# FFN's first layer: 12 of 16 column groups by Strassen's method on whole numbers, and x1 to DRAM and back for all tiles

### Which function is being tuned?

```python
def _act_quant(x, bits=8):
    qb = float(2 ** (bits - 1) - 1)
    scale = qb / jnp.clip(jnp.max(jnp.abs(x), axis=-1, keepdims=True), EPS, None)
    return jnp.clip(jnp.round(x * scale), -qb, qb) / scale
def _weight_quant(w):
    s = jnp.clip(jnp.mean(jnp.abs(w)), EPS, None)
    return jnp.clip(jnp.round(w / s), -1.0, 1.0) * s
def _bitlinear(x, w, bits=8):
    return jnp.einsum('bsi,oi->bso', _act_quant(x, bits), _weight_quant(w))

x = _layernorm(x + attention(x))                # x1
h = _bitlinear(x, w_up)                         # 2048 -> 4096
h = jnp.square(jax.nn.relu(h))
x = _layernorm(x + _bitlinear(h, w_down))       # 4096 -> 2048
```

### What does the change do?

Two column blocks make a group: with the 1024 rows and 2048 inputs it is a product of 2x2 quarters, of 64 matmuls. Groups 0, 1, 14 and 15 stay as they were. Groups 2 to 13 take 7 quarter products of 8 matmuls each. GpSimd forms sums of the weight quarters (4 operations of 128x512 for a piece, in float16) and once for all groups sums of the rows' quarters (4 operations of 128x1024 for a pair of tiles). Products 1, 6, 7 and 4 add up in one PSUM bank, with ScalarE copying the partial sums out between them; VectorE adds three of the copies to other products, and then takes maximum and square as before. The sums of rows take the place of x1's tiles 0 to 3, so all eight tiles go to DRAM and back. The ring has three buffers in place of four after the attention, and six float16 weight buffers stand in place of eight. The order of the weights in a piece is changed on the host, and the loads of the second layer's first pieces are placed anew among the other work.

```diff
-    _s = _p % 5 if _p < N5 else (0, 1, 2, 5)[(_p - N5) % 4]
+    _s = _p % 5 if _p < N5 else (_p - N5) % 3
...
+FAST = range(2, 14)
+PRODUCTS = {1: (("q", 0), ("x", 0, 0)), 2: (("q", 1), ("x", 0, 1)), 3: (("s", 2), ("x", 1, 1)),
+            4: (("q", 3), ("t", 3)), 5: (("s", 0), ("t", 0)), 6: (("s", 1), ("t", 1)), 7: (("q", 2), ("t", 2))}
...
-    x1_dram = nc.dram_tensor("x1_dram", [4 * P, D], F32,
+    x1_dram = nc.dram_tensor("x1_dram", [OWN * P, D], F32,
...
+        wqh = [at(f"wqh{i}", D, FP16, R_K + 4096 * i) for i in range(6)]
+        wsm = [at(f"wsm{i}", 1536, FP16, (R_I if i < 2 else R_K + 24576) + 3072 * (i % 2)) for i in range(4)]
+        xs = [at(f"xs{i}", 4096, FP16, R_Y + 8192 * i) for i in range(4)]
+        part = [at(f"part{i}", 512, F32, o_) for i, o_ in enumerate((R_I + 6144, R_I + 12800))]
...
+        A_BANK, B_BANK, D_BANK, E_BANK = (4, 5), 0, 1, 2
+        def PART_OF(g, m):
+            return {1: 0, 7: 0, 6: 1}[m]
...
                 def clip(n):
-                    if n >= 8:
+                    if n >= 40:
                         p.wait_ge(pe4_, c("pe", "w", n - 8))
+                    elif n in (34, 35):
+                        p.wait_ge(pe4_, c("pe", "p", FAST[-1], 3))
+                    elif n >= 36:
+                        p.wait_ge(pe4_, c("pe", "w", n - 8))
+                    elif n >= 6:
+                        p.wait_ge(pe4_, c("pe", "w", n - 6))
                     elif n == 4:
                         p.wait_ge(dve3, c("dve3", "xq", 7))
-                        p.wait_ge(spilled[1], 16)
-                        p.wait_ge(spilled[3], 16)
+                        p.wait_ge(spilled[7], 16)
                     p.wait_ge(dve4_, c("dve", "wint", n))
-                    p.tensor_scalar(wq[n % 8][:], ringi[SLOT[("wf", n)]][:], 1.0, -1.0,
+                    p.tensor_scalar((wqh if n < 32 else wq)[wslot(n)][:], ringi[SLOT[("wf", n)]][:], 1.0, -1.0,
                                     op0=ALU.min, op1=ALU.max).then_inc(pool4_, 1)
                     c.up("pool", "wq", n)
...
+                def wsums(n):
+                    a11, a12, a21, a22 = (wqh[n % 6][:, q * 512:(q + 1) * 512] for q in range(4))
+                    s1, s2, s4 = (wsm[n % 4][:, k * 512:(k + 1) * 512] for k in range(3))
+                    if n // 2 - 2 in FAST:
+                        p.wait_ge(pe4_, c("pe", "p", n // 2 - 2, 3))
+                    elif n == 6:
+                        p.wait_ge(spilled[5], 16)
+                    own()
+                    p.tensor_tensor(s1, a21, a22, op=ALU.add).then_inc(pool4_, 1)
+                    c.up("pool")
+                    own()
+                    p.tensor_tensor(a21, a11, a21, op=ALU.subtract).then_inc(pool4_, 1)
+                    c.up("pool")
+                    own()
+                    p.tensor_tensor(s2, a22, a21, op=ALU.subtract).then_inc(pool4_, 1)
+                    c.up("pool", "s2", n)
+                    own()
+                    p.tensor_tensor(s4, a12, s2, op=ALU.subtract).then_inc(pool4_, 1)
+                    c.up("pool", "s4", n)
...
+                def xsums(t):
+                    p.wait_ge(dve3, c("dve3", "xT", t + 4))
+                    p.wait_ge(act3, c("act3", "xT", t + 4))
+                    if t == 0:
+                        for i in range(4):
+                            p.wait_ge(spilled[i], 16)
+                    b11, b21, b12, b22 = (ap3(xqA, (t + 4 * half) * D + odd * P, [[OWN * D, P], [2 * P, 8], [1, P]])
+                                          for half in range(2) for odd in range(2))
+                    t1, t2, t3, t4 = (ap3(xs[i], t * P, [[4096, P], [512, 8], [1, P]]) for i in range(4))
+                    p.tensor_tensor(t1, b12, b11, op=ALU.subtract).then_inc(pool4_, 1)
+                    c.up("pool")
+                    own()
+                    p.tensor_tensor(t2, b22, t1, op=ALU.subtract).then_inc(pool4_, 1)
+                    c.up("pool")
+                    p.tensor_tensor(t3, b22, b12, op=ALU.subtract).then_inc(pool4_, 1)
+                    c.up("pool")
+                    own()
+                    p.tensor_tensor(t4, b21, t2, op=ALU.subtract).then_inc(pool4_, 1)
+                    c.up("pool", "xs", t)
...
+                for t in range(3):
+                    xsums(t)
+                clip(4)
+                clip(5)
+                xsums(3)
+                for g in range(FAST[0] - 1, FAST[-1] + 1):
+                    if g + 1 in FAST:
+                        wsums(2 * g + 2)
+                        wsums(2 * g + 3)
+                    clip(2 * g + 4)
+                    clip(2 * g + 5)
+                for n in range(32, NPC):
...
+                def product(g, m):
+                    weights, rows = PRODUCTS[m]
+                    bnk = A_BANK[g % 2] if m in (1, 6, 7, 4) else D_BANK if m == 2 else B_BANK
+                    if m == 1:
+                        e.wait_ge(dve4_, c("dve", "h", 2 * g - 3, 0) if g - 2 in FAST else c("dve", "h", g - 2, 0))
+                    elif m == 2:
+                        e.wait_ge(dve4_, c("dve", "h", 2 * g - 2, 0) if g - 1 in FAST else c("dve", "h", 3, 0))
+                    elif m == 5:
+                        e.wait_ge(dve4_, c("dve", "h", 2 * g - 2, 1) if g - 1 in FAST else c("dve", "h", 2, 0))
+                    elif m == 3:
+                        e.wait_ge(dve4_, c("dve", "sum", g, 22))
+                    else:
+                        e.wait_ge(act4_, c("act", "part", g, {6: 1, 7: 6, 4: 7}[m]))
+                    if m == 6 and g == FAST[0]:
+                        e.wait_ge(pool4_, c("pool", "xs", 3))
+                    for k in range(8):
+                        n, k2 = 2 * g + k // 4, k % 4
+                        if k2 == 0:
+                            if m <= 2:
+                                e.wait_ge(pool4_, c("pool", "wq", n))
+                            elif m == 6:
+                                e.wait_ge(pool4_, c("pool", "s2", n))
+                            elif m == 3:
+                                e.wait_ge(pool4_, c("pool", "s4", n))
+                        at0 = weights[1] * 512 + k2 * P
+                        w_ = (wqh[n % 6] if weights[0] == "q" else wsm[n % 4])[:, at0:at0 + P]
+                        if rows[0] == "t":
+                            x_ = xs[rows[1]][:, k * 512:(k + 1) * 512]
+                        else:
+                            x_ = ap3(xqA, rows[1] * 4 * D + (2 * k + rows[2]) * P, [[OWN * D, P], [D, 4], [1, P]])
+                        i = e.matmul(bank(bnk), w_, x_, start=m in (1, 2, 5) and k == 0,
+                                     stop=k == 7, skip_group_check=True)
+                    i.then_inc(pe4_, 1)
+                    c.up("pe", "p", g, m)
...
+                for g in FAST:
+                    product(g, 1)
+                    if g == FAST[0]:
+                        product(g, 2)
+                        product(g, 6)
+                    else:
+                        product(g - 1, 3)
+                        product(g, 6)
+                        product(g, 2)
+                    product(g, 7)
+                    product(g, 5)
+                    product(g, 4)
+                product(FAST[-1], 3)
+                for half in range(2):
+                    for kb in range(28, 32):
+                        up(kb, half)
...
+                def summed(g, which):
+                    m, copy, src, dst = {11: (2, 1, D_BANK, D_BANK), 12: (3, 6, B_BANK, B_BANK),
+                                         22: (5, 7, B_BANK, E_BANK), 21: (4, 0, 0, 0)}[which]
+                    kb, half = 2 * g + which // 10 - 1, which % 10 - 1
+                    if which == 21:
+                        square(kb, half, A_BANK[g % 2])
+                        return
+                    v.wait_ge(pe4_, c("pe", "p", g, m))
+                    v.wait_ge(act4_, c("act", "part", g, copy))
+                    if which == 22:
+                        own()
+                    done(v.tensor_tensor(bank(dst), bank(src), part[PART_OF(g, copy)][:], op=ALU.add), "sum", g, which)
+                    own()
+                    square(kb, half, dst)
...
+                for g in FAST:
+                    if g - 1 in FAST:
+                        summed(g - 1, 12)
+                    summed(g, 11)
+                    wint(2 * g + 4)
+                    summed(g, 22)
+                    summed(g, 21)
+                    wint(2 * g + 5)
+                summed(FAST[-1], 12)
...
+                def copied(g, m):
+                    a.wait_ge(pe4_, c("pe", "p", g, m))
+                    if m == 7:
+                        a.wait_ge(dve4_, c("dve", "sum", g, 11))
+                    elif g - 1 in FAST:
+                        a.wait_ge(dve4_, c("dve", "sum", g - 1, 12 if m == 6 else 22))
+                    done(a.activation(part[PART_OF(g, m)][:], bank(A_BANK[g % 2]), AF.Copy), "part", g, m)
...
+                for g in FAST:
```

(171 more changed lines are left out.)

48 lines of the change are left out of this document (28 added, 20 removed).

### What did one profiled run look like?

How to read it: one execution, slowest core, us unless ns; L and a number is a source line. 1 busy time by engine, 2 the same in 40 slices (tenths; PEclk the granted TensorE clock), 3 DMA queues, 4 the chain that set the end, 5 groups by cost and what they waited for, 6 DMA issues and landing times.

```text
span 1067.1 us, 16761 instructions; the slowest of 8 cores (1049.6 to 1067.1 us)
## 1 busy us (share of the span) xinstructions
PE 982.8 (92%) x5248; PEld 472.3 (44%) x5248; DVE 678.0 (64%) x986; ACT 475.5 (45%) x541; POOL 282.5 (26%) x172
## 2 busy tenths in 40 slices
PE   1678878999999999999999999999999999999996
PEld 1566644444333333334444444444444444444442
DVE  0478867676667667654888875555557997442444
ACT  1056566788899998994344111111111641000001
POOL 1777543121222222200010022222224214422200
PEclk9899868888999999999999999999999999999999
DMA  9999911888799999966788554444446804744033
GB/s 277 345 338 333 342 43 43 270 266 277 253 312 300 290 274 322 307 207 189 275 285 283 195 192 142 144 152 155 158 158 220 289 36 162 271 151 140 33 158 158
DMA packets 33634, 233.35 MB, mean 219 GB/s; under 512 B 3728, under 2 KB 4880, under 8 KB 5648
## 3 DMA queue, kind: packets, MB, share of 16 engines
q1 hardware_dynamic: 30672, 220.75, 61.4%
q10 hardware_dynamic: 2736, 10.49, 2.8%
q0 software_dynamic: 144, 1.05, 0.3%
HBM read 219.69 MB, written 12.58 MB: 218 GB/s over the span
## 4 chain that ended last, share of the span: by engine, by line
PE 81%; DMA 6%; DVE 5%; issue 4%; ACT 2%; POOL 1%; DVEq 0%; SPq 0%; ACTq 0%; POOLq 0%
PE ps L803 19%; PE ps L890 16%; PE ps L624 12%; PE ps L648 11%; PE ps L749 9%; DMA ring<-x_pc 6%; PE ps L860 4%; PE ps L664 3%; PE ps L504 2%; ACT e L1427 1%; DVE ring L1153 1%; DVE hTi L1258 1%; PE ps L686 1%; PE ps L576 1%; PE ps L554 1%
## 5 line engine op out<-in xcount | busy, mean ns | idle before, releaser
L1427 ACT ACTIVATE e<-ps,negB 128x1024 bf16<-128x1024 f32 (+2 forms) x288 | 289.3, 1040 | 44.5 <-PE ps L624 31.2
L469 POOL TENSOR_SCALAR wq<-ring 128x2048 bf16<-128x2048 int32 x64 | 127.0, 1994 | 410.1 <-DVE ring L1153 198.6
L803 PE MATMUL ps<-xqA,wq 128*128 128x512 bf16 x1024 | 222.0, 379 | 1.2 <-ACT xqA L1460 1.2
L624 PE MATMUL ps<-q,kf 128*128 128x512 bf16 (+1 forms) x576 | 173.4, 377 | 13.8 <-ACT e L1427 8.6
L648 PE MATMUL ps<-e,zt 128*128 128x512 bf16 (+1 forms) x576 | 169.6, 378 | 2.9 <-ACT e L1427 2.3
L890 PE MATMUL ps<-wq,hT 128*128 128x512 bf16 x768 | 165.9, 379 | 0.0
L803 PEld LDWEIGHTS ps<-xqA,wq 128*128 128x128 bf16 x1024 | 100.1, 98 | 121.3 <-issue 1.6
L458 POOL CAST wob<-ring 128x2048 bf16<-128x2048 f32 x32 | 61.0, 1908 | 231.0 <-DMA ring<-wo_pc 108.8
L1491 ACT ACTIVATE rl<-ps 128x512 f32<-128x512 f32 x64 | 38.2, 597 | 179.2 <-PE ps L803 163.4
L890 PEld LDWEIGHTS ps<-wq,hT 128*128 128x128 bf16 x768 | 75.1, 98 | 90.6
L749 PE MATMUL ps<-wp,q 128*128 128x512 bf16 x512 | 112.3, 379 | 0.0
(11 more groups left out here) (160 smaller groups left out, 1028.5 us busy)
## 6 DMA issues: line engine op xcount, KB each, us to landing
ring<-w_pc SPq DMA_DIRECT2D x128, 1024.0 KB, 7.1
ring<-x_pc SPq DMA_DIRECT2D x32, 1024.0 KB, 13.6
ring<-wo_pc SPq DMA_DIRECT2D x32, 1024.0 KB, 10.0
out_own<-y SPq DMA_DIRECT2D x7, 1024.0 KB, 4.0
y<-x_own SPq DMA_DIRECT2D x5, 1024.0 KB, 10.2
y<-x_dram ACTq DMA_DIRECT2D x4, 1024.0 KB, 9.7
x_dram<-yt ACTq DMA_DIRECT2D x3, 1024.0 KB, 11.5
yt<-x_own SPq DMA_DIRECT2D x2, 1024.0 KB, 23.7
```

Source lines behind the costliest of these rows:

```text
L469: p.tensor_scalar(wq[n % 8][:], ringi[SLOT[("wf", n)]][:], 1.0, -1.0, op0=ALU.min, op1=ALU.max).then_inc(pool4_, 1)
L624: i = e.matmul(ps[:, at0 + o_:at0 + o_ + w], Kf[:, ko:ko + P], rhs, start=True, stop=not p_.diag)
L803: i = e.matmul(bank(bnk), wq[n % 8][:, k % 4 * 512 + b * P:k % 4 * 512 + (b + 1) * P], ap3(xqA, half * 4 * D + k * P, [[OWN * D, P], [D, 4 ...
L1427: a.activation(E[k % 3][:, 0:p_.width], ps[:, at0:at0 + p_.width], AF.Exp, scale=CSC, bias=negB[:, p_.n:p_.n + 1]).then_inc(act2, 1)
```

### How long did it take before?

| what | us |
|---|---|
| time, median of 3 runs | 1068.62 (1057.37 to 1171.83) |
| profiled execution, its own time | 1068.78 |
| span of the slowest core (others from 1049.6) | 1067.1 |
| PE busy | 982.8 (92%) |
| DVE busy | 678.0 (64%) |
| ACT busy | 475.5 (45%) |
| POOL busy | 282.5 (26%) |
| first layer's matmuls, busy | 222.0 |
| second layer's matmuls, its first column group apart, busy | 165.9 |

### Faster or slower?

Run time went up by 5.3%.

The kernel takes 1121.55 us (median of 4 runs, 1120.5 to 1124.48) beside 1068.01 us of the kernel before on the same chip: 1.0529 times as long, 95% interval 1.048 to 1.0577. It became slower by some 53 us. The ratio goes by the fast executions alone (in a slow one the cores of a die show a lower granted clock), so it is not the quotient of these two medians.

A forecast was written before the change was run, and what follows sets the result against it. The slowest of the TensorE (12.1 us a group), GpSimd (12.8) and VectorE (13.0 or more) chains was to set the pace: 13.4 us a group, 0.5 less than before, 6 us over 12 groups, giving 1062 us, range 1043 to 1088.

The forecast's parts named there:

- forecast to take 6 us less: First layer's groups 2 to 13: 13.4 us a group, 0.5 less than before, 6 us over 12 groups.
- TensorE would need 12.1 us a group: Groups of 7 products: 56 matmuls, 12.1 us in place of 13.9, 20.8 us less over 12 groups at best.
- the term of GpSimd's chain: Per group: eight sums 7.6 us, two clips 4.5, together 12.1, with waits between dependent sums some 12.8 us.
- the likeliest case: Slowest chain sets the pace at 13.4 us a group, 1062 us in all; within 2%: 0.77.
- VectorE's chain of sum, relu, maximum, square and rounding: Per group: 10.8 us of work, 1.8 us of waits for relu, and handshakes: 13.0 us or a little more.
- The strongest way to the other side: GpSimd's sums and VectorE's roundings collide: 16 us a group, 25 us lost, 1093 us; slower by over 2%: 0.15.
- the sums of the rows mostly fit in before the third group: Rows' sums, some 30 us of GpSimd, mostly fit in before the third group; nothing added for them.
- the stores and reloads of x1 lie off the path: Stores and reloads of x1's tiles lie off the path; nothing added for them.

### Why was the prediction wrong?

The forecast was 1062 us, 6 less than before; the kernel took 1121.55, some 53 more. The main cause: GpSimd, which forms the sums that Strassen's method needs, became the slowest engine. One of the twelve groups that go by seven products took 15.8 us, where it took 13.9 before and where TensorE now needs 12.1. With the sums of the weights left out from group 4 on, a group took 12.2 us and the ratio to the kernel before fell from 1.053 to 1.022; with these sums, the sums of the rows and four reloads of x1 left out, it was 0.999.

The twelve groups, forecast to take 6 us less, took 22.9 us more. The layer's other four groups took 23.0 us more and the output projection 6.7, where the prediction added nothing.

- That TensorE would need 12.1 us a group was right: 12.2 with the sums left out, in a stretch where it is busy for 119.3 of 120 us.
- The step that failed is the term of GpSimd's chain, put at 12.8 us a group; it measured 15.7. Three parts of it: a sum of 512 columns was scaled down from one of 2048 columns (3.6 us) to 0.95, and took 1.16 with 0.13 to the next; eight of them are 10.3 us and not the 8.3 allowed for sums and waits. Sums of 512 and 1024 columns took 1.16 and 2.12 us, so by estimate about 0.2 us of a sum doesn't go with its columns, and scaling leaves that out. The clips, taken at 2.25 each, were quicker, 1.89, which gave back 0.7. And two sums a group began within a rounding of VectorE and took 0.79 longer, 1.6 us, which the likeliest case left out.
- The trace of before already held a sign of that. Its clip of 2.25 us is the mean of eight: five took 1.89 us, and three, which began within a rounding, 2.79 to 2.91. From 720 to 800 us no clip began within a rounding, and all took 1.89. The clips from 720 to 800 us, one of the long clips, and two roundings in a row, of which the second was running when that clip began, kernel before:

```profile
L469 POOL TENSOR_SCALAR wq<-ring 128x2048 bf16<-128x2048 int32 x11 | 20.8, 1892 | 55.2 <-PE ps L803 45.1 <-DVE ring L1153 10.0
...
806.94 2.79 POOL L469 TENSOR_SCALAR wq<-ring 128x2048 bf16<-128x2048 int32 x1 [5.01 <-PE ps L803]
...
805.51 2.47 DVE L1153 TENSOR_SCALAR ring<-ring,rsdnv 128x2048 int32<-128x2048 f32 x2
```

- That VectorE's chain of sum, relu, maximum, square and rounding would take 13 us or more was not borne out: without GpSimd's sums it followed TensorE at 12.2 us, and its roundings then took 1.27 us, not the 1.6 that was added up. With roundings as long as in the kernel after it needs at most some 13.0 us (an estimate), well under GpSimd's 15.7.
- The strongest way to the other side was named rightly: GpSimd's sums and VectorE's roundings in each other's way, 16 us a group (15.8 measured). That the 16 came so close is partly luck: the measured 1.6 us on the forecast chain of 12.8 would have made 14.4, and the rest came of the undisturbed sums, which were priced too low. With the roundings left out the twelve groups took 168.8 us in place of 189.4. So the contention costs 20.6 us and would by itself have undone the forecast gain of 6 us. Its weight was too low, and its time, 1093 us, too short, as it held the groups alone.
- That the sums of the rows mostly fit in before the third group and cost nothing was wrong. With them left out the kernel took 15 us less: 5.4 between the layer's first matmul and the first product, and 8 in the groups, where GpSimd started behind.
- That the stores and reloads of x1 lie off the path was wrong for the reloads; for the stores it was not tried. The reloads of tiles 0 to 3 are issued right after the groups and share the DMA engines with the second layer's first weight pieces, whose rounding stands in VectorE's order ahead of squares that TensorE waits for. With them left out TensorE's gap there fell from 16.9 to 5.6 us, the stage from the last product to the second layer from 46.7 to 37.5, and the time by 14 us.

What stays open: the output projection takes 6.7 us longer, and still 5.6 with the sums of weights and rows and those reloads left out. There TensorE waits 7.8 us for ScalarE's step of the norm on the slowest core, 2.2 before, and 7.6 with the three left out. ScalarE now also issues four more stores in that order, and the ring has three buffers; neither was tried. Nor were the last 8 us of waits at the layer's end, where, in the chain of the run with these three left out, a load of 7.9 us follows straight on a clip: three ring buffers in place of four are the likely reason, but that is argued, not shown.

### What carries over to other kernels?

Fewer matmuls move work to engines that add: price these additions per operation, at the size at which they run, with the step to the next dependent one, before the saving is counted. A mean over a stretch with two kinds of instruction, short ones and stretched ones, hides both: look at the single ones. Two engines that lock each other out cost both, so add up what they do at the same time and not each alone. And traffic that is moved to a boundary between stages is priced against what is loaded there: an in-order engine that waits for a late piece holds back everything behind it.

### What did the runs show of the hardware?

- A float16 sum of two operands on GpSimd took 1.155 us for 128x512 and 2.12 for 128x1024 where nothing disturbed it, with 0.13 us between two that depend on each other; VectorE's in float32 of 128x512 with one operand in PSUM took 0.69.
- A rounding of 128x2048 on VectorE and a sum on GpSimd keep each other waiting: 1.95 us in place of 1.16 for the sum, 1.28 to 1.87 for the rounding. In the kernel before, a clip of 128x2048 on GpSimd that began within a rounding took 2.79 to 2.91 us in place of 1.89.
- TensorE's granted clock was 0.93 from 720 to 819 us, where it waited for GpSimd once a group, and 1.00 there before, and 1.00 in stretches of the groups without the sums. In one such place, after a wait of 2.06 us, eight matmuls took 3.52 us where eight take 1.89 ahead of it (TensorE in order of time, kernel after):

```profile
790.39 1.89 PE L953 MATMUL ps<-xqA,wsm 128*128 128x512 f16 x8
792.12 1.03 PE L953 MATMUL ps<-xs,wsm 128*128 128x512 f16 x4
795.21 1.13 PE L953 MATMUL ps<-xs,wsm 128*128 128x512 f16 x4 [2.06 <-POOL wsm L536]
796.13 3.52 PE L953 MATMUL ps<-xqA,wqh 128*128 128x512 f16 x8
```

  The clock granted from 796.0 to 799.4 us is 0.50, the lower of its two levels (1.2 in place of 2.4 GHz). In the groups this cost little, since GpSimd, not TensorE, set their pace.
